# Issuing the second load of x from ScalarE in a fused layer norm, gated scan and fp8 matmul

## What was changed

The function that issues the four loads moves from SyncE's program to ScalarE's, where it stands behind the y work of the step; its waits and semaphores stay. The loads of the last two groups stand at steps 49 and 52 and not 50 and 54. The other groups keep their steps (7, 11, 14, 18, ... 46, 50, 54 and 57).

```diff
--- before.py
+++ after.py
@@ -79,7 +79,7 @@
     LAST_BACK = [BACK_STEP[g * EB + EB - 1] for g in range(G)]
     Q_STEP = [6, 10] + [LAST_BACK[g - 2] + 1 for g in range(2, G)]
     STORE_STEP = [LAST_BACK[g] + 2 for g in range(G - 1)]
-    AGAIN_STEP = [7, 11] + [LAST_BACK[g - 2] + 3 for g in range(2, G - 2)] + [50, 54]
+    AGAIN_STEP = [7, 11] + [LAST_BACK[g - 2] + 3 for g in range(2, G - 2)] + [49, 52]
 
     KERNEL_SCALE = {3: 1, 5: 2, 6: 3}
     KERNEL_ROUND = {3: 0, 4: 1, 6: 2, 7: 3}
@@ -354,18 +354,6 @@
                     sp.wait_ge(py_done, (g - 1) * EB)
                 sp.dma_start_transpose(x_q[:, i].rearrange("p t k c -> p (t k) c"), flat(n_q[:, i])).then_inc(q_turned[i], 16)
 
-            def load_again(g):
-
-                if g >= G - 2:
-                    sp.wait_ge(xn_ready, g * TT)
-                elif g >= 2:
-                    sp.wait_ge(out_ready, (g - 1) * EB)
-                else:
-                    sp.wait_ge(kq_ready, 2 * g + 2)
-                for quad in range(QUADS):
-                    sp.dma_start(again_of(g)[quad_parts(quad)], quad_rows(x_in, g, quad)).then_inc(
-                        (x_again_loaded if g < G - 2 else last_again_loaded)[g % 2], 16)
-
             def store(g):
                 sp.wait_ge(out_ready, g * EB + EB)
                 for quad in range(QUADS):
@@ -405,9 +393,6 @@
                     turn_hi(s // EB + 1)
                 if s == Q_STEP[0]:
                     turn_q(0)
-                for g in range(G):
-                    if s == AGAIN_STEP[g]:
-                        load_again(g)
                 if s % EB == 0 and s // EB + 3 < G:
                     load_group(s // EB + 3)
             sp.wait_ge(out_ready, LAST)
@@ -586,6 +571,18 @@
                 mine = kern[:].rearrange("p k (i b e) -> p k i b e", i=QUADS, b=EB)[:, :, :, eb]
                 nc.scalar.activation(kernel_part(eb, 0).rearrange("p k (i e) -> p k i e", i=QUADS), mine, ACT.Copy,
                                      scale=s_inverse[:, 1:2]).then_inc(kv_ready, 1)
+
+            def load_again(g):
+
+                if g >= G - 2:
+                    act.wait_ge(xn_ready, g * TT)
+                elif g >= 2:
+                    act.wait_ge(out_ready, (g - 1) * EB)
+                else:
+                    act.wait_ge(kq_ready, 2 * g + 2)
+                for quad in range(QUADS):
+                    act.dma_start(again_of(g)[quad_parts(quad)], quad_rows(x_in, g, quad)).then_inc(
+                        (x_again_loaded if g < G - 2 else last_again_loaded)[g % 2], 16)
 
             def scale_y(k):
                 act.wait_ge(py_done, k + 1)
@@ -665,6 +662,9 @@
                 for k in backs(s):
                     scale_y(k)
                     bias_y(k)
+                for g in range(G):
+                    if s == AGAIN_STEP[g]:
+                        load_again(g)
             act.wait_ge(out_ready, LAST)
             act.wait_ge(out_half_ready[1], 1)
             store_last(act, 1, range(QUADS // 2, QUADS))
```

## The computation

```python
xn = layernorm(x)                       # x: 4 x 2048 x 512, float32
z = sigmoid(xn @ Wz.T + bz)             # Wz, Wh: 512 x 512
h_tilde = xn @ Wh.T + bh
h = scan: h_t = (1 - z_t + 1e-8) * h_(t-1) + z_t * h_tilde_t   # along the 2048 tokens
q = fp8(bf16(xn) / s_in); kq = fp8(kernel / s_k)
y = bf16((q @ kq) * (s_in * s_k)) + bias
return x + h + y
```

## Baseline

| | |
|---|---|
| time, median of 3 runs | 416.41 us (415.34 to 416.79) |
| profiled execution | 415.65 us |
| its span | 413.8 us |
| TensorE busy | 396.7 us (96%) |
| VectorE busy | 340.5 us (82%) |
| ScalarE busy | 332.9 us (80%) |
| GpSimd busy | 265.4 us (64%) |
| granted TensorE clock, mean | 0.992 |
| chain that ended last | TensorE 90%, VectorE 3%, DMA 2%, SyncE's issues 2% |

### Its profile

The page is one execution under the profiler, slowest core; times in us unless marked ns, Lnnn a source line. Parts: engine busy times, 40 slices in busy tenths (PEclk is TensorE's granted clock), DMA queues, the critical chain, the costliest instruction groups (busy, mean ns, idle before and its releaser), DMA issues.

```text
span 413.8 us, 6462 instructions
## 1 busy us (share of the span) xinstructions
PE 396.7 (96%) x1884; PEld 186.2 (45%) x1884; DVE 340.5 (82%) x510; ACT 332.9 (80%) x544; POOL 265.4 (64%) x405
## 2 busy tenths in 40 slices
PE   3999999999999999999999999999999999999991
PEld 2754444444344444444444444444444444444441
DVE  4887989999997878788788878878887878898764
ACT  3976899998778877887887788788778789997561
POOL 5566687878867657666765766666576665645532
PEclk9999999999999999999999999999999999999996
DMA  7946098849999998989899899989989999999744
GB/s 225 307 156 155 26 180 177 161 94 252 206 281 189 238 189 202 181 172 225 171 234 192 196 186 174 225 168 232 194 196 157 225 184 216 198 193 188 146 103 101
DMA packets 174260, 77.54 MB, mean 187 GB/s; under 512 B 98956, under 2 KB 165004, under 8 KB 174220
## 3 DMA queue, kind: packets, MB, share of 16 engines
q1 hardware_dynamic: 173136, 76.56, 90.1%
q10 hardware_dynamic: 1084, 0.53, 0.6%
HBM read 36.18 MB, written 16.78 MB: 128 GB/s over the span
## 4 chain that ended last, share of the span: by engine, by line
PE 90%; DVE 3%; DMA 2%; SPq 2%; ACT 1%; issue 1%; POOL 0%; DVEq 0%; ACTq 0%
PE pz L966 13%; PE py L978 13%; PE ph L966 13%; PE ph L960 12%; PE pz L960 12%; PE pz L961 12%; PE ph L961 12%; SPq L341 1%; DMA x_lo<-n_lo 1%; DMA w_natural<-in_L_attn_Wz_dram 1%; PE py L946 1%; DVE n_lo L744 0%; ACT z L607 0%; DVE w_natural L829 0%; DVE ph L786 0%
## 5 line engine op out<-in xcount | busy, mean ns | idle before, releaser
L485 POOL TENSOR_SCALAR a<-a 128x512 f32<-128x512 f32 x64 | 42.9, 671 | 89.3 <-ACT a L612 86.6
L960 PE MATMUL ph<-x_hi,w_hi 128*128 128x512 f16 (+1 forms) x256 | 95.9, 376 | 0.1
L960 PE MATMUL pz<-x_hi,w_hi 128*128 128x512 f16 x252 | 95.5, 379 | 0.4 <-DMA x_hi<-n_hi 0.3
L961 PE MATMUL ph<-x_hi,w_lo 128*128 128x512 f16 (+1 forms) x256 | 95.8, 376 | 0.0
L961 PE MATMUL pz<-x_hi,w_lo 128*128 128x512 f16 x252 | 95.5, 379 | 0.0
L480 POOL TENSOR_TENSOR out_sb<-out_sb,x_again 128x512 f32<-128x512 f32 x56 | 87.9, 1574 | 10.3 <-DMA x_again<-in_L_attn_x_dram 4.4
L607 ACT ACTIVATE z<-pz,cols,unscale 128x512 f32<-128x512 f32 x64 | 49.5, 774 | 43.1 <-PE pz L966 43.1
L744 DVE TENSOR_TENSOR n_lo<-xn,n_hi 128x512 f16<-128x512 f32 x60 | 44.4, 740 | 35.2 <-ACT n_hi L549 33.8
L966 PE MATMUL pz<-x_lo,w_hi 128*128 128x512 f16 (+1 forms) x260 | 65.9, 376 | 0.6 <-DMA x_lo<-n_lo 0.6
L966 PE MATMUL ph<-x_lo,w_hi 128*128 128x512 f16 (+1 forms) x264 | 66.0, 373 | 0.0
L978 PE MATMUL py<-x_q,kq 128*128 128x512 bf16 x256 | 64.4, 379 | 0.0
(11 more groups left out here) (93 smaller groups left out, 482.1 us busy)
## 6 DMA issues: line engine op xcount, KB each, us to landing
x_ring<-in_L_attn_x_dram SPq DMA_DIRECT2D x14, 1024.0 KB, 6.4
x_again<-in_L_attn_x_dram SPq DMA_DIRECT2D x56, 256.0 KB, 4.7
out_dram<-out_sb SPq DMA_DIRECT2D x56, 256.0 KB, 4.8
x_ring<-in_L_attn_x_dram SPq DMA_DIRECT2D x16, 256.0 KB, 5.8
out_dram<-x_ring SPq DMA_DIRECT2D x4, 256.0 KB, 4.1
out_dram<-out_sb SPq DMA_DIRECT2D x6, 128.0 KB, 2.5
w_natural<-in_L_attn_Wz_dram SPq DMA_DIRECT2D x8, 64.0 KB, 3.7
w_natural<-in_L_attn_Wz_dram SPq DMA_DIRECT2D x4, 128.0 KB, 3.7
```

The lines of the kernel that those rows point to most:

```text
L960: pe.matmul(dst, w_hi[:, w, kb, cut], x_hi[:, slot, tiles, kb], start=(kb == 0), stop=False)
L961: pe.matmul(dst, w_lo[:, w, kb, cut], x_hi[:, slot, tiles, kb], start=False, stop=False)
```

## Forecast, written ahead of the run

The prediction took TensorE to bound the kernel and added stalls of 2.0 and 0.6 us near the end: 416.4 + 2.6 = 419.0 us. Leaning slightly shorter, it gave 418.6 us, range 415.7 to 422.3.

## Measured

The kernel now needs 3.5% more time.

The kernel after takes 430.32 us (median of 4 runs, 428.85 to 432.65) beside 416.17 us before (one run more than in the table of before): ratio 1.0348, 95% interval 1.0306 to 1.0391. It is slower by 14 us, outside the predicted range. Its profiled execution has a span of 427.8 us, 14.0 us more.

The account below looks back on a forecast made before the run.

Parts of the forecast that it names:

- the work costs nothing until a matmul waits, and is absorbed in the steady part: Whole kernel: moved work is free until a matmul waits; steady part absorbs 2.2 us per four steps, ScalarE idling 0.96 us a step.
- Issue time, 2.2 us for four loads: ScalarE, each set of four loads: issuing takes 2.2 us, taken from SyncE's 0.50 and 1.07 us and ScalarE's own 0.44 us each.
- The rival with almost no cost on ScalarE: ScalarE's issues overlap the activation's end, cost about 0.3 us, no matmul waits: 416.3 us; within 0.3% had chance 0.36.
- The stall of y_bf at step 56: Near the end: ScalarE 5.0 us late, step 55's first y copy ends at 358.9, y matmuls of step 56 stall 2.0 us.
- those of step 59 another 0.6: After the load of step 57: the copy at 372.76 ends at 380.3 against 377.66 + 2.0, another 0.6 us.
- the next two: Near the end, the two steps after step 50 and its idle time: ScalarE's delay is 1.5 us, before 2.8 after 52.
- 1.8 and 3.0 us for four issues: Alternative issue times for four loads in the same sum: 1.8 us gives only 0.4 us of loss, 3.0 about 6.
- Near step 13 it is behind, but the transposed tiles lose perhaps 0.3 us.: Around step 13: ScalarE runs late, but the transposed tiles lose only perhaps 0.3 us.
- a possible gain: The one stall near 109 us: the only possible gain, under 1 us; chance of faster by over 0.3%: 0.06.

## Afterwards

### Why the prediction was wrong

**The main cause.** The measured 14 us (416.2 to 430.3) are two losses, and the larger is a collision of DMAs. Moved to ScalarE, the four loads of group 2, 1 MB in all, begin at 104.8 us, 0.3 us ahead of the transpose of x_lo (the low parts of the normalised x) for group 4, and not 2 us behind it. That transpose then lands 9.8 us after its issue, where it took 4.5. TensorE, which had 0.6 us of waiting there, idles 5.9 us and then works at 1.2 GHz for 5 us: 8.0 us together. It is shown both ways. With these four loads alone back on SyncE the kernel took 423.2 us, and with them still on ScalarE but one step later 423.1, each with no more than the 0.6 to 0.7 us of waiting of before. With every load on SyncE and only these four put ahead of the transpose it took 422.6 us beside 415.4, with a wait of 4.8 us.

**That the work costs nothing until a matmul waits, and is absorbed in the steady part: right.** From 121 to 300 us the kernel after loses nothing, though ScalarE issues four loads in every fourth step. Until step 47 the lateness stays at the 8.0 us of step 16.

**Issue time, 2.2 us for four loads: about right in the middle, short elsewhere.** In the middle stretch four took 1.94 us, at group 2 3.2 us. Near the end the five sets took 3.2, 3.2, 4.0, 1.9 and 3.5 us. The rival with almost no cost on ScalarE had the overlap right: each issue ran beside the 0.7 us of the activation before it, but ScalarE then stood idle 1.3 to 3.4 us and not 0.3.

**The stall of y_bf at step 56: right in mechanism and place, its size partly by luck.** The prediction said that ScalarE, with two y tiles a step and no idle time, would be 5.0 us late and make the y matmuls of step 56 wait 2.0 us, and those of step 59 another 0.6. They waited 1.74 + 0.29 us at step 56 and not at all at 59. But the copy they waited for ended at 368.4 us where it had ended at 354.0, which is 6.4 us of lateness beyond the 8.0 of the first loss. It made no longer stall because TensorE had itself lost 1.6 us to a wait for x_lo at 337 us. With ScalarE kept busy by dummy copies of 1.9 and 2.6 us at the same places, and every load on SyncE, the kernel took 420.35 us beside 416.25, with one wait of 2.5 us at that step. The sum itself is slightly off in places: the 1.5 us of delay given for "the next two" steps holds after one, and with 1.8 and 3.0 us for four issues its own steps give 0.7 and 6.7 us, where it has 0.4 and about 6.

**The failed step: "Near step 13 it is behind, but the transposed tiles lose perhaps 0.3 us."** The loss there was 8.0 us. ScalarE was in fact about 3 us late, but SyncE issued the transposes on time: that of x_hi at 98.6 us, against 98.7 before, and that of x_lo at 105.1, against 105.3. What made x_lo late was its transfer, which the loads begun on ScalarE slowed, and the prediction has no term for the transfers. Moving an issue to another engine also moves the transfer against its neighbours, and this transpose was the one that already landed 0.6 us late. The row was there: the 0.6 us of idle time before the matmuls that read x_lo, the largest wait of TensorE after the start. The prediction turned it into a possible gain and did not ask what would happen if that transfer were slowed.

**The second step that failed: the clock was left out.** Every wait was priced at its own length. The wait of 5.9 us brought 2.9 us more through matmuls at half clock. Of the late loss 13.8 - 8.0 - 1.6 - 2.0 = 2.2 us remain beside its two waits. About 1.7 of them are the half clock behind the wait for y_bf, for the 12 matmuls begun from 369.76 us took 4.3 us where they take 2.6 at full clock. The other 0.5 us are not traced to a cause.

**A second wait for x_lo was not foreseen either.** In the kernel after, the x_lo of group 13 landed 12.5 us after its issue, with the loads of group 14 begun on ScalarE 1.9 us ahead of it and those of group 11 behind it, and TensorE waited 1.6 us. Before, it had landed after 5.3 us, 5 us before it was read. With SyncE issuing everything at the new steps the loads of group 14 also stood ahead of this transpose, yet it landed after 5.8 us, nothing waited, and the kernel took 415.7 us. So here standing ahead is not enough, and the loss needs the issue from ScalarE. With the loads of groups 10 to 15 back on SyncE both late waits were gone.

**One set of DMA engines.** The transpose took 9.8 us beside ScalarE's loads, and 6.5 us behind the same loads in SyncE's own order, where it was also issued 2.3 us later. Its landing times, 114.9 and 113.9 us, lie 1 us apart. The Trainium skill, "DMA: Bandwidth & Descriptors", section "Issuing engines are not separate DMA queues", says that DMAs begun by any engine run on the same 16 DMA engines and interleave, so that issuing from several saves only issue time. These two landing times agree with it.

**What stays open.** How the DMA engines divide their time between the loads and the transpose was not measured. One megabyte at the 209 to 217 GB/s of that stretch would be about 5 us, an estimate near the 5.3 us of delay, but no run varied the size. Nor was the x_lo collision near the end tried by itself, so which of the two sets of loads beside it slowed it, and why the same order on SyncE did not, is not shown.

### What to carry to other kernels

Before moving a DMA's issue to another engine, write down which latency-critical transfers stand beside it in time, and where it will land among them. Order against them can matter more than issue time: 0.3 us ahead and 2 us behind differed by 8 us here. A transfer with even a small wait behind it in the trace has no slack, so keep bulk loads behind it, or a step away. Even 5 us of slack were used up once, near the end. An engine with slack on average may have none for a stretch, so price its worst stretch, and add what the clock loses after each idle time of TensorE.

### What the hardware showed

- Half clock came after idle times of 5.9 us (4.8 and 3.4 us in two experiments) and also behind 2.0 and 2.5 us of waiting for y_bf and 2.6 us for x_lo. In the kernel after, the wait of 1.6 us at 337 us was not followed by it, and neither was one of 3.1 us at 331 us when group 2's loads stood one step later. In that run the two waits for y_bf at step 56, 1.75 and 0.29 us, left the clock at full speed, where 1.74 and 0.29 us at the same step had halved it in the kernel after. The length of the wait did not decide by itself.
- An issue of four DMAs of 256 KB held ScalarE up until it ended. It ran beside the y_biased before it (0.7 us), and the next z began 0.1 to 0.4 us behind its end. In between ScalarE stood idle 1.3 us in the middle stretch and up to 3.4 us near the end.
- One DMA transpose in flight near plain loads took 4.4 to 14 us to land. That of group 4 took 4.5 with the loads 1.9 us behind it, 7.3 with them 0.2 us behind, 9.8 with them begun 0.3 us ahead on another engine, and 6.5 behind them in one engine's order.
